# Down products three chunks behind, rows ahead of weights, four weight buffers, and a shared final sum

## The diff under test

The down products of a chunk are issued three chunks behind its up and gate products; the places where the inputs of the next block are turned, the results of the block before are copied, turned, weighted and scattered move with them. SyncE issues the rows of block b and then the weights and biases of block b+1. Weights and biases have four buffers each; the two new weight buffers are the first 3072 columns of the arrays that held queries and keys, free when the attention's products are done. At the end all four loads of the first array are issued before those of the second; the last quarter of the second is loaded, added and stored in two halves; the base is added first, to two quarters by VectorE and to two by GpSimd.

```diff
+WRING = 4
+PIECES = [(i, slice(0, 8 * D)) for i in range(3)] + [(3, slice(0, 4 * D)), (3, slice(4 * D, 8 * D))]
...
+    w_ring = [w_sb[:, 0], w_sb[:, 1]] + [st[:].rearrange("p a s -> p (a s)")[:, 0:3 * 1024] for st in (q_st, k_st)]
...
-        load_block(0)
-        load_block(1)
+        for b in range(2):
+            load_rows(b)
+            load_weights(b)
         store_base(PAIRS - 1)
+        load_weights(2)
         for b in range(2, EARLY):
-            load_block(b)
+            load_rows(b)
+            if b + 1 == EARLY:
+                sp.wait_ge(S["table_out"], 2)
+            load_weights(b + 1)
...
+        def load_weights(b):
...
+            if b == 2:
+                sp.wait_ge(score_ps, STEPS)
+                sp.wait_ge(max_done, STEPS)
+            if b >= WRING:
+                sp.wait_ge(S["up_ps"], HC * (b - WRING + 1))
...
+            if b >= WRING:
+                sp.wait_ge(S["ysb_done"], b - WRING + 1)
...
         for i in range(4):
-            for k in range(2):
-                sp.dma_start(chosen[k][i], y_rows_d[k][:, 8 * D * i:8 * D * i + 8 * D]).then_inc(y_landed[i], 16)
-        for i in range(4):
-            sp.wait_ge(sum_done, 2 * i + 2)
-            sp.dma_start(out_rows[:, 8 * D * i:8 * D * i + 8 * D], final[i]).then_inc(out_landed, 16)
+            sp.dma_start(chosen[0][i], y_rows_d[0][:, 8 * D * i:8 * D * i + 8 * D]).then_inc(y1_landed[i], 16)
+        for n, (i, cols) in enumerate(PIECES):
+            rows = slice(8 * D * i + cols.start, 8 * D * i + cols.stop)
+            sp.dma_start(chosen[1][i][:, cols], y_rows_d[1][:, rows]).then_inc(y2_landed[n], 16)
+        for n, (i, cols) in enumerate(PIECES):
+            rows = slice(8 * D * i + cols.start, 8 * D * i + cols.stop)
+            sp.wait_ge(sum_done, 2 + n + 1)
+            sp.dma_start(out_rows[:, rows], final[i][:, cols]).then_inc(out_landed, 16)
...
             up_gate(b, 0)
             last_pair(pair_products, HC * b)
             if b > 0:
-                down(b - 1, 2)
+                down(b - 1, 1)
             up_gate(b, 1)
             last_pair(pair_products, HC * b + 1)
             if b > 0:
-                down(b - 1, 3)
+                down(b - 1, 2)
             up_gate(b, 2)
             last_pair(pair_products, HC * b + 2)
+            if b > 0:
+                down(b - 1, 3)
+            turn_in(b + 1)
+            up_gate(b, 3)
+            last_pair(pair_products, HC * b + 3)
             down(b, 0)
             if b > 0:
                 turn_out(b - 1)
-            turn_in(b + 1)
-            up_gate(b, 3)
-            last_pair(pair_products, HC * b + 3)
-            down(b, 1)
...
-                if c == 2 and b > 0:
+                if c == 3 and b > 0:
                     y_out(b - 1)
...
-                    if b > 0:
-                        y_rows(b - 1)
+                if c == 0 and b > 1:
+                    y_rows(b - 2)
...
-            if n % HC == 3 and n > HC:
-                scatter(n // HC - 1)
+            if n % HC == 0 and n > HC:
+                scatter(n // HC - 2)
+        scatter(BLOCKS - 2)
         scatter(BLOCKS - 1)
+        pool.wait_ge(base_landed, 16)
...
+            nc.gpsimd.tensor_tensor(final[i], final[i], base[:, 8 * D * i:8 * D * i + 8 * D], ALU.add
+                                    ).then_inc(base_added, 1)
```

More of the change, by code:

```diff
@@ L460, in main_stage @@
     w_sb = sb("w_sb", [P, 2, 3 * 1024], F32R)
-    b_sb = sb("b_sb", [P, 2, BW])
+    b_sb = sb("b_sb", [P, WRING, BW])
     x_sb = sb("x_sb", [P, 2, 4, XW])
@@ L499, in main_stage @@
                                          for n in ("xin_landed", "acc_stored", "scattered")]
-    w_landed, w2_landed, b_landed, x_landed, added = [
-        [sem(f"{n}{i}") for i in range(2)] for n in ("we_landed", "we2_landed", "be_landed", "xe_landed", "added")]
+    w_landed, w2_landed, b_landed = [[sem(f"{n}{i}") for i in range(WRING)]
+                                     for n in ("we_landed", "we2_landed", "be_landed")]
+    x_landed, added = [[sem(f"{n}{i}") for i in range(2)] for n in ("xe_landed", "added")]
+    w_ring = [w_sb[:, 0], w_sb[:, 1]] + [st[:].rearrange("p a s -> p (a s)")[:, 0:3 * 1024] for st in (q_st, k_st)]
     base_landed, out_landed = sem("base_landed"), sem("out_landed")
-    y_landed, sum_done = [sem(f"y_landed{i}") for i in range(4)], sem("sum_done")
+    y1_landed, y2_landed = [[sem(f"{n}{i}") for i in range(len(PIECES))] for n in ("y1_landed", "y2_landed")]
+    sum_done, base_added = sem("sum_done"), sem("base_added")
     names = ("o_turned att_done xres_done ve_done rs_done xhat_done xt_ps xt_done route_step "
@@ L577, in store_base, with load_rows @@
                 sp.dma_start(acc_pairs[f, u], x_res[32 * u:32 * u + 32, f % 2]).then_inc(acc_stored[f % 2], 16)
-        def load_block(b):
-            par = b % 2
-            e = sp.value_load(table[0:1, 0, b:b + 1], min_val=0, max_val=EXPERTS - 1)
+        def load_rows(b):
+            par, tiles = b % 2, ROW_TILES[b]
             row = sp.value_load(table[0:1, 1, b:b + 1], min_val=0, max_val=EXPERTS * REGION - BLOCK)
@@ L587, in load_block @@
                 sp.wait_ge(S["weight_done"], b - 1)
-            tiles = ROW_TILES[b]
             sp.dma_start(x_sb[:, par, 0:tiles], sorted_d[bass.ds(row, P * tiles), :].rearrange(
                 "(j p) w -> p j w", p=P)).then_inc(x_landed[par], 16)
-            if b >= 2:
-                sp.wait_ge(S["up_ps"], HC * (b - 1))
-            w_of = w_d[bass.ds(e, 1)].rearrange("a p n -> (a p) n")
[L594 to L599, removed]
+        def load_weights(b):
+            if b >= BLOCKS:
+                return
+            e = sp.value_load(table[0:1, 0, b:b + 1], min_val=0, max_val=EXPERTS - 1)
+            if b == 2:
[3 more added lines that the diff above has]
+                sp.wait_ge(S["up_ps"], HC * (b - WRING + 1))
+            w_of = w_d[bass.ds(e, 1)].rearrange("a p n -> (a p) n")
+            w = w_ring[b % WRING].bitcast(F32)
+            sp.dma_start(w[:, 0:2048], w_of[:, 0:2048]).then_inc(w_landed[b % WRING], 16)
+            if b >= WRING:
+                sp.wait_ge(S["ysb_done"], b - WRING + 1)
+            sp.dma_start(b_sb[:, b % WRING], b_d[bass.ds(e, 1)].rearrange("a p n -> (a p) n")
+                         ).then_inc(b_landed[b % WRING], 16)
+            sp.dma_start(w[:, 2048:], w_of[:, 2048:]).then_inc(w2_landed[b % WRING], 16)
         setup_sync(sp)
@@ L630, in _ @@
         sp.wait_ge(scattered[(PAIRS - 1) % 2], P * PAIRS // 2)
-        sp.wait_ge(S["table_out"], 2)
         for b in range(EARLY, BLOCKS):
-            load_block(b)
+            load_rows(b)
+            load_weights(b + 1)
         for par in range(2):
@@ L636, in _ @@
         for i in range(4):
-            for k in range(2):
-                sp.dma_start(chosen[k][i], y_rows_d[k][:, 8 * D * i:8 * D * i + 8 * D]).then_inc(y_landed[i], 16)
-        for i in range(4):
-            sp.wait_ge(sum_done, 2 * i + 2)
-            sp.dma_start(out_rows[:, 8 * D * i:8 * D * i + 8 * D], final[i]).then_inc(out_landed, 16)
-        sp.wait_ge(out_landed, 64)
+            sp.dma_start(chosen[0][i], y_rows_d[0][:, 8 * D * i:8 * D * i + 8 * D]).then_inc(y1_landed[i], 16)
[6 more added lines that the diff above has]
+            sp.dma_start(out_rows[:, rows], final[i][:, cols]).then_inc(out_landed, 16)
+        sp.wait_ge(out_landed, 16 * len(PIECES))
     @block.tensor
@@ L757, in up_gate @@
             if c == 0:
-                pe.wait_ge(w_landed[par], 16 * (b // 2 + 1))
+                pe.wait_ge(w_landed[b % WRING], 16 * (b // WRING + 1))
                 pe.wait_ge(S["xh_done"], b + 1)
                 pe.wait_ge(S["xl_done"], b + 1)
-            w = w_sb[:, par].rearrange("p (m a c k) -> p m a c k", m=3, a=2, c=HC)
+            w = w_ring[b % WRING].rearrange("p (m a c k) -> p m a c k", m=3, a=2, c=HC)
             if n >= 2:
@@ L777, in down @@
             if c == 0:
-                pe.wait_ge(w2_landed[par], 16 * (b // 2 + 1))
-            w = w_sb[:, par].rearrange("p (m a c k) -> p m a c k", m=3, a=2, c=HC)
+                pe.wait_ge(w2_landed[b % WRING], 16 * (b // WRING + 1))
+            w = w_ring[b % WRING].rearrange("p (m a c k) -> p m a c k", m=3, a=2, c=HC)
             pe.wait_ge(S["hi_done"], n + 1)
@@ L823, in _ @@
                 turn_out(b - 1)
-            turn_in(b + 1)
-            up_gate(b, 3)
-            last_pair(pair_products, HC * b + 3)
-            down(b, 1)
-        down(BLOCKS - 1, 2)
-        down(BLOCKS - 1, 3)
+        for c in range(1, HC):
+            down(BLOCKS - 1, c)
         turn_out(BLOCKS - 1)
@@ L871, in gates @@
             if c == 0:
-                act.wait_ge(b_landed[par], 16 * (b // 2 + 1))
+                act.wait_ge(b_landed[b % WRING], 16 * (b // WRING + 1))
             act.wait_ge(S["gate_ps"], n + 1)
@@ L877, in gates @@
             nc.scalar.activation(hid[:, n % 4, 0:cols], ps_g[n % 2][:, 0:cols], ACT.Silu,
```

(28 more changed lines are left out.)

## What the kernel has to compute

```python
x = x + attention(layernorm(x))
h = layernorm(x)
top_vals, top_idx = top_k(h @ Wg + bg, 2)
combine = one_hot(top_idx) * softmax(top_vals)          # summed over the two choices
u = einsum("td,edh->eth", h, W0) + b0
g = silu(einsum("td,edh->eth", h, W1) + b1)
y = einsum("eth,ehd->etd", u * g, W2) + b2
x = x + einsum("te,etd->td", combine, y)
```

## Where the time went without the edit

| what | before |
|---|---|
| time, median of 3 runs (lowest to highest) | 1054.47 us (1050.79 to 1063.02) |
| the profiled execution, its own time and its span | 1055.82 us, 1053.8 us |
| TensorE matmul busy | 968.7 us, 92% |
| VectorE busy | 900.4 us, 85% |
| ScalarE busy | 731.5 us, 69% |
| GpSimd busy | 285.9 us, 27% |
| TensorE busy in 900 to 910, 1000 to 1010, 1010 to 1020, 1020 to 1030 us | 9.70, 8.90, 7.46, 6.77 us |
| VectorE busy in the same stretches | 7.90, 7.97, 6.82, 5.95 us |
| share of the DMA engines in the same stretches | 0.69, 0.91, 0.82, 0.17 |
| share of the DMA engines in 1040 to 1054 us | 0.91 |

### One profiled run, no edit

The page is one execution under the profiler, slowest core; times in us unless marked ns, Lnnn a source line. Parts: engine busy times, 40 slices in busy tenths (PEclk is TensorE's granted clock), DMA queues, the critical chain, the costliest instruction groups (busy, mean ns, idle before and its releaser), DMA issues.

```text
span 1053.8 us, 21074 instructions
## 1 busy us (share of the span) xinstructions
PE 968.7 (92%) x7491; PEld 468.1 (44%) x7491; DVE 900.4 (85%) x2102; ACT 731.5 (69%) x1367; POOL 285.9 (27%) x341
## 2 busy tenths in 40 slices
PE   4899899999999999999999999999999989999970
PEld 3543333433333343343334334333434767777870
DVE  6898879999989999998999999999921887787874
ACT  6406768788768878876887887787787656666650
POOL 3301111351323035133212512202110354444431
PEclk9856979999989999997999999999999999999995
DMA  4535602242332233233133222302140468766766
GB/s 127 149 96 168 188 30 72 113 102 79 116 75 69 88 106 104 62 114 82 66 107 93 92 62 84 72 2 84 32 152 1 147 210 291 230 198 225 238 223 249
DMA packets 64998, 126.31 MB, mean 120 GB/s; under 512 B 16150, under 2 KB 39390, under 8 KB 59262
## 3 DMA queue, kind: packets, MB, share of 16 engines
q1 hardware_dynamic: 52942, 94.71, 29.7%
q0 software_dynamic: 10400, 29.05, 7.9%
q10 hardware_dynamic: 1552, 1.23, 0.4%
HBM read 71.62 MB, written 52.20 MB: 118 GB/s over the span
## 4 chain that ended last, share of the span: by engine, by line
PE 61%; DVE 23%; issue 5%; DMA 4%; ACT 3%; SPq 2%; POOL 0%; DVEq 0%; POOLq 0%
PE bank L681 23%; PE bank L694 20%; DVE blockmax L932 15%; PE bank L739 5%; PE bank L740 4%; PE bank L741 4%; PE bank L663 2%; DVE hid L1258 1%; SPq L559 1%; DVE hid_l L1266 1%; ACT xs L244 1%; PE bank L711 1%; DMA k_st<-partk 1%; DMA x_in<-y_scratch 1%; DMA b_sb<-b_scratch 1%
## 5 line engine op out<-in xcount | busy, mean ns | idle before, releaser
L839 ACT ACTIVATE probs<-bank 128x512 f32<-128x512 f32 x1024 | 560.4, 596 | 192.9 <-PE bank L681 146.3
L932 DVE TENSOR_REDUCE blockmax<-bank 128x1 f32<-128x512 f32 x1024 | 638.3, 681 | 36.7 <-PE bank L663 34.6
L663 PE MATMUL bank<-k_st,q_st 48*128 48x512 f32 x1024 | 422.0, 488 | 9.2 <-DVE blockmax L932 5.5
L681 PE MATMUL bank<-q_st,k_st 50*128 50x512 f32 x1024 | 387.9, 458 | 3.2 <-DMA q_st<-m_parts 3.2
L694 PE MATMUL bank<-probs,vh 128*17 128x256 f32 x4096 | 331.4, 396 | 15.4 <-ACT o_sb L847 15.3
L681 PEld LDWEIGHTS bank<-q_st,k_st 50*128 50x128 f32 x1024 | 156.8, 190 | 220.0 <-ACT probs L839 210.4
L663 PEld LDWEIGHTS bank<-k_st,q_st 48*128 48x128 f32 x1024 | 176.0, 195 | 52.4 <-DVE blockmax L932 47.2
L694 PEld LDWEIGHTS bank<-probs,vh 128*17 128x17 f32 x4096 | 68.5, 96 | 193.3 <-ACT probs L839 110.5
L1408 POOL DMA_INDIRECT y_scratch<-y_row,to_row x82 | 85.4, 1042 | 110.2 <-DVE y_row L1300 91.9
L1398 POOL DMA_INDIRECT sorted_scratch<-x_row,slot_i x64 | 62.9, 983 | 132.5 <-DVE slot_i L1061 115.4
L877 ACT ACTIVATE hid<-bank,b_sb 128x512 f32<-128x512 f32 (+4 forms) x92 | 58.6, 637 | 53.3 <-PE bank L741 27.6
(11 more groups left out here) (207 smaller groups left out, 730.7 us busy)
## 6 DMA issues: line engine op xcount, KB each, us to landing
w_sb<-w_scratch SPq DMA_DIRECT2D x23, 1024.0 KB, 6.6
sorted_scratch<-blank SPq DMA_DIRECT2D x8, 2112.0 KB, 7.8
w_scratch<-w_hl POOLq DMA_DIRECT2D x24, 512.0 KB, 3.0
w_sb<-w_scratch SPq DMA_DIRECT2D x23, 512.0 KB, 3.7
w_raw<-in_L_ffn_W_dram POOLq DMA_DIRECT2D x24, 256.0 KB, 3.0
x_sb<-sorted_scratch SPq DMA_DIRECT2D x17, 264.0 KB, 3.6
parts_scratch<-partq SPq DMA_DIRECT2D x4, 1024.0 KB
parts_scratch<-partk SPq DMA_DIRECT2D x4, 1024.0 KB
```

Source lines behind the costliest of these rows:

```text
L663: nc.tensor.matmul(ps_m[s % 3][:], q_st[rows, buf, q:q + P], k_st[rows, buf, 512 * j:512 * j + 512], start=True, stop=True, tile_position= ...
L681: nc.tensor.matmul(ps_s[s % 3][:], k_st[rows, buf, P * t:P * t + P], q_st[rows, buf, q:q + 512], start=True, stop=True, tile_position=(HAL ...
L839: nc.scalar.activation(probs[:, g % PROBS, j, :], ps_s[s % 3][:], ACT.Exp).then_inc(probs_done, 1)
L932: vec.tensor_reduce(blockmax[:, u % 2, c, j:j + 1], ps_m[s % 3][:], AX.X, ALU.max).then_inc(max_done, 1)
```

## Measured

New time over old: 0.9894, so faster.

| | before | after |
|---|---|---|
| median of 20 runs | 1065.92 us (1050.79 to 1090.40) | 1060.48 us (1039.16 to 1088.07) |
| ratio after to before | | 0.9894, 95% interval 0.9851 to 0.9936 |
| the profiled execution, its own time and its span | 1055.82 us, 1053.8 us | 1047.82 us, 1045.9 us |

The change makes the kernel about 1.1% faster, some 11 us (0.64% to 1.49%). The ratio is not that of the two medians, because it compares only runs at most 1.5% above the fastest of the same kernel.

A forecast was written before the change was run, and what follows sets the result against it. The prediction took TensorE to bound the full expert blocks, with short blocks waiting for weights and biases. Savings of 8.6 + 4.5 + 1 = 14.1 us take 1054.5 to about 1041 us, range 1035 to 1050.

The forecast's parts named there:

- The level: Whole kernel: the starting time of 1054.5 us, from which the forecast savings lead to about 1041 us.
- The sum: Expert stage, about the last 200 us: savings of 8.6 + 4.5 + 1 = 14.1 us.
- Full blocks: Expert blocks of 512 rows: down products three chunks behind remove a 0.54 us TensorE wait per block, 16 x 0.54 = 8.6 us.
- Short blocks: Last blocks of 256 rows: four buffers let weights and biases be requested more than a block earlier, saving 4.5 us.
- The end: After the last landing: one half-width add instead of two adds would save 1.9 us; counted as 1 us for the nearly full queue.
- The slower case: Expert blocks: rows queue behind weights, 1 us late in each of 23 blocks, giving about 1077 us; chance of slower 0.05.

## Afterwards

### Why the prediction was right in direction and wrong in its number

The main cause of the gain: before, VectorE weighted four tiles of a block's results (1.03 us) just ahead of the hidden product and the low part that the third down product needs, so TensorE, which issued that down product only two chunks later, lost 0.54 us in nearly every full block. The change removes this loss twice over: with four buffers but neither measure the expert stage took 238.41 us, with the weighting behind the low part alone 229.15, with three chunks of distance alone 229.59, with both 227.88. Moving that weighting behind the low part, alone in the kernel before, made nine of ten full blocks 9.26 us instead of 9.80 (the tenth took 10.87), and the expert stage 7.3 us shorter. The second cause is the four buffers with the new order of the loads: added to the kernel before with the new final sum, they shortened the stage up to the last products by 4.5 us, 3.8 of it in the three blocks before the last.

- **The level (wrong).** The step that failed is "so 1054.5 becomes about 1041": it set the forecast on a median of three runs of the kernel before. Over 20 runs that kernel's median is 1065.92 us and the changed kernel's 1060.48, and their runs spread by 39.6 and 48.9 us, while the forecast's range was 15 us wide, 1035 to 1050. The eight traces reach the first Silu of the experts at 810.6 to 831.7 us. From 60 us to just ahead of it, the mean granted clock was 0.96 in the earliest and 0.92 in the latest, though the attention's code is the same in both. Measured: a ratio of 0.9894 where 1041 of 1054.5 is 0.987.
- **The sum (14.1 us forecast, 13.1 us in the profiled expert stage).** It came out close by luck, through errors that cancel: the blocks of 512 rows gave 7.7 us where 8.6 were forecast, the rest up to the last products 8.0 where 4.5 were, and from there on 2.7 us were lost where 1 was to be gained.
- **Full blocks (8.6 us forecast, 0.54 us in each of 16, by the greater distance).** The stall was read rightly, but a full block gained 0.45 us, not 0.54: three chunks behind, the first down product of a block waits about 0.17 us for ScalarE's copy of the block before. Of the 7.7 us, up to 1.7 (an estimate, half of 3.4 us) are a stretch at half clock that only the trace before has, in block 2. Crediting the distance was half right. With the weighting put back ahead of the low part, full blocks stay at 9.36 us; with the distance put back to two and the weighting late they take 9.23. Each is enough, the distance is the dearer of the two in full blocks, and VectorE's order was missed as a cause.
- **Short blocks (4.5 us forecast, TensorE's waits for weights).** Mis-sized: the three blocks before the last went from 21.9 to 15.9 us, 6.0 less. The buffers and the new order of the loads alone brought them to 18.1; the late weighting and the distance, which the forecast credits with nothing here, gave the other 2.1. The blocks of 448, 384 and 320 rows, which it leaves out, gave 1.4 more. With two buffers and the old order put back the three took 24.0 us, 6.8 of them at half clock.
- **The end (1 us gain forecast).** Wrong in sign: it became 2.0 us longer, 18.94 to 20.92. The forecast priced the adds that remain after the last landing and took VectorE's at 1.2 us. One of them took 3.01 us while GpSimd added beside it and ended 1.08 us after GpSimd's, the first store went out 12.6 us after the first load, and the DMA queue ran partly empty for about 2 us. With all base adds on VectorE the same loads and stores took 18.33 us. Another 0.7 us, not foreseen, is lost ahead of it: the last block but one is now weighted and scattered right in front of the last.
- **The slower case** (rows late by 1 us in each block behind the weights) did not happen: TensorE waited for no rows from 840 us to the last product.

The attention itself is the same in both: where the clock was 1.00 in both traces, the last 256 of its 1024 exponentials on ScalarE took 179.3 us before (630.0 to 809.3) and 179.4 after (635.1 to 814.5). Its 5 us more in the profiled execution after are 2.4 us ahead of the first exponential and 2.8 us behind it, where the clock stood at 0.50 for 61 us instead of 41. The ratio's interval, 0.64% to 1.49%, includes the 13 us (1.24%) of the expert stage. What stays open: why the clock fell at other places in each execution, what the four buffers give without the new order of the loads, and the greater distance in the kernel before with nothing else changed.

### What to carry to other kernels

When an engine waits for one small result, look first at what stands ahead of it in the producer's own order: moving 1 us of work that nobody needs yet was worth as much here as a deeper pipeline (9.3 us of the stage against 8.8, each alone with four buffers), and alone with two buffers it still gave 7.3. A deeper pipeline holds buffers longer: with two of them ScalarE waited 28.7 us in all for biases. Helping an adder with a second engine can hold up the first; price it by a row in which both run.

### What the runs showed of the hardware that was not expected

- A VectorE add of two 128x1024 float32 tiles in SBUF took 1.21 to 1.23 us alone, and 2.90 to 3.22 us in the five traces in which a GpSimd add of the same size ran beside it. The GpSimd add took 2.34 us. In all five the VectorE add ended 1.08 or 1.09 us after the GpSimd add, however early it had started: it was held until that add was done, not slowed in proportion.
- The attention's end moved by about 21 us between traces of the same attention code, with a mean granted clock from 0.96 in the earliest to 0.92 in the latest, so absolute times of two kernels from a few runs compare badly, while distances in a stretch at clock 1.00 repeat within 0.1 us (9.36 us per full block in three kernels).
